# Experts of a vision tower: two slot tiles per round on TensorE, in place of one

## What was changed

TensorE handles tiles in pairs. A round runs the 128-row parts of the first layers of tiles j + 2 and j + 3, then the 64-row remainders of both, then the transposes of tiles j + 4 and j + 5, then the second layers of tiles j and j + 1. `xe_h`, `xe_l` and the PSUM bank of the transposes get two buffers, `hT` and `b1s` four, `xin` six. ScalarE and VectorE take their work in the matching order: ScalarE first copies the tokens of tiles 0 to 3, and then makes the hidden values; VectorE fetches two tiles' weights and then makes two tiles' outputs.

```diff
@@ -51,7 +51,8 @@
 G = TOPK * TILES
 HM = MT // 2
 GC = 6
-XINS = 4
+XINS = 6
+HTS = 4
 VALS = 6
 TOK = 3
 EPS = 1e-5
@@ -184,15 +185,16 @@
 
         area.again()
         front.again()
-        hT = [area.take(HID).rearrange("p (m n) -> p m n", m=MT) for p in range(2)]
+        hT = [t.rearrange("p (m n) -> p m n", m=MT)
+              for t in (area.take(HID), area.take(HID), spare[:, 0:HID], spare[:, HID:2 * HID])]
         xin = [area.take(D) for p in range(XINS)]
         ysum = area.take(D)
         yout = [area.take(D) for p in range(2)]
-        xe_h = area.take(SLOTS)
-        xe_l = area.take(SLOTS)
+        xe_h = [area.take(SLOTS) for p in range(2)]
+        xe_l = [area.take(SLOTS) for p in range(2)]
         w1s_h = [area.take(HID) for p in range(2)]
         w1s_l = [area.take(HID // 2) for p in range(2)]
-        b1s = [area.take(MT) for p in range(2)]
+        b1s = [area.take(MT) for p in range(HTS)]
         b2t = front.take(E * D).rearrange("p (e d) -> p e d", e=E)
         x2 = [front.take(D) for k in range(3)]
         x2T_h = [front.take(128)[0:DA] for k in range(3)]
@@ -267,7 +269,7 @@
         gram = [sx[m][:, 0, 0:HH * XW].rearrange("p (h n) -> p h n", n=XW) for m in range(2)]
         gcls = [bank[2 + m][halves[m], 256:256 + HH * (VA + 1)].rearrange("p (h v) -> p h v", h=HH) for m in range(2)]
         HP = sx
-        XP, YP = bank[0], bank[1:3]
+        XP, YP = (bank[0], bank[3]), bank[1:3]
         P = [sx[k][:, :, 0:HW].rearrange("p t (h n) -> p t h n", n=N) for k in range(2)]
         edges = [bank[3][:, NPATCH * k:NPATCH * (k + 1)] for k in range(2)]
 
@@ -851,33 +853,33 @@
 
             def tokens_out(j):
 
+                p = j % 2
                 act.wait_ge(xe_done, j + 1)
-                if not isinstance(j, int) or j:
-                    act.wait_ge(l1_done, 2 * j)
-                act.copy(xe_h, XP[:, 0:SLOTS]).then_inc(xe_ok, 1)
+                if j >= 2:
+                    act.wait_ge(l1_done, 2 * j - 2)
+                act.copy(xe_h[p], XP[p][:, 0:SLOTS]).then_inc(xe_ok, 1)
                 for u in range(2):
-                    act.copy(xe_l[DL_ * u:DL_ * (u + 1)], XP[0:DL_, SLOTS:2 * SLOTS]).then_inc(xe_ok, 1)
-
-            def hidden_out(j, p):
-
+                    act.copy(xe_l[p][DL_ * u:DL_ * (u + 1)], XP[p][0:DL_, SLOTS:2 * SLOTS]).then_inc(xe_ok, 1)
+
+            def hidden_out(j):
+
+                p = j % 2
                 act.wait_ge(l1_done, 2 * j + 2)
-                if not isinstance(j, int) or j >= 2:
-                    act.wait_ge(l2_done, j - 1)
+                if j >= HTS:
+                    act.wait_ge(l2_done, j - HTS + 1)
                 for mt in range(MT):
-                    act.activation(hT[p][:, mt, :], HP[p][:, mt // HM, SLOTS * (mt % HM):SLOTS * (mt % HM) + SLOTS],
-                                   ACT.Relu, bias=b1s[p][:, mt:mt + 1], scale=1.0).then_inc(h_ok, 1)
-
-            tokens_out(0)
-            for p in range(2):
-                tokens_out(p + 1)
-                hidden_out(p, p)
-            for jj in range(1, ST // 2 - 1):
-                for p in range(2):
-                    tokens_out(2 * jj + p + 1)
-                    hidden_out(2 * jj + p, p)
-            tokens_out(ST - 1)
-            for p in range(2):
-                hidden_out(ST - 2 + p, p)
+                    act.activation(hT[j % HTS][:, mt, :],
+                                   HP[p][:, mt // HM, SLOTS * (mt % HM):SLOTS * (mt % HM) + SLOTS],
+                                   ACT.Relu, bias=b1s[j % HTS][:, mt:mt + 1], scale=1.0).then_inc(h_ok, 1)
+
+            for j in range(4):
+                tokens_out(j)
+            for j in range(0, ST, 2):
+                hidden_out(j)
+                if j and j + 2 < ST:
+                    tokens_out(j + 2)
+                    tokens_out(j + 3)
+                hidden_out(j + 1)
 
 
         @block.vector
@@ -1391,11 +1393,12 @@
 
                 if not isinstance(j, int) or j >= 2:
                     dve.wait_ge(l1_done, 2 * j - 2)
-                    dve.wait_ge(h_ok, MT * j - MT)
+                if j >= HTS:
+                    dve.wait_ge(h_ok, MT * (j - HTS + 1))
                 e = dve.value_load(texp_i[0:1, bass.ds(j, 1)], min_val=0, max_val=E - 1)
                 dve.tensor_copy(w1s_h[p], w1h[:, bass.ds(e, 1), :].rearrange("p a n -> p (a n)")).then_inc(w1s_ok, 1)
                 dve.tensor_copy(w1s_l[p], w1l[:, bass.ds(e, 1), :].rearrange("p a n -> p (a n)")).then_inc(w1s_ok, 1)
-                dve.tensor_copy(b1s[p], b1t[:, bass.ds(e, 1), :].rearrange("p a m -> p (a m)")).then_inc(w1s_ok, 1)
+                dve.tensor_copy(b1s[j % HTS], b1t[:, bass.ds(e, 1), :].rearrange("p a m -> p (a m)")).then_inc(w1s_ok, 1)
 
             dve.wait_ge(w1_in, 16 * (2 * E + 2))
             dve.wait_ge(b1T_done, 1)
@@ -1433,15 +1436,14 @@
                     dve.wait_ge(add_out, 16 * (j - 1))
                 dve.tensor_scalar(yout[p], ysum, gslot[:, bass.ds(j, 1)], None, ALU.mult).then_inc(y_ok, 1)
 
-            for p in range(2):
-                fetch_w1(p + 2, p)
-                outputs(p, p)
-            for jj in range(1, ST // 2 - 1):
-                for p in range(2):
-                    fetch_w1(2 * jj + p + 2, p)
-                    outputs(2 * jj + p, p)
-            for p in range(2):
-                outputs(ST - 2 + p, p)
+            for j in range(2, 4):
+                fetch_w1(j, j % 2)
+            for j in range(0, ST, 2):
+                if j + 4 < ST:
+                    fetch_w1(j + 4, 0)
+                    fetch_w1(j + 5, 1)
+                outputs(j, 0)
+                outputs(j + 1, 1)
 
 
         @block.tensor
@@ -1808,35 +1810,39 @@
             def expert_of(j):
                 return pe.value_load(texp_i[0:1, bass.ds(j, 1)], min_val=0, max_val=E - 1)
 
-            def transpose_tokens(j, p, nth):
-                pe.wait_ge(get_in[p], 16 * (nth + 1))
-                if not isinstance(j, int) or j:
-                    pe.wait_ge(xe_ok, 3 * j)
-                pe.transpose(XP[:, 0:SLOTS], xin[p][:, 0:DH_], ident[:, :])
-                pe.transpose(XP[0:DL_, SLOTS:2 * SLOTS], xin[p][:, DH_:D], ident[:, :]).then_inc(xe_done, 1)
-
-            def first_layer(j, p):
-                pe.wait_ge(xe_ok, 3 * j + 3)
-                pe.wait_ge(w1s_ok, 3 * j + 3)
-                if not isinstance(j, int) or j >= 2:
-                    pe.wait_ge(h_ok, MT * j - MT)
-                for mt in range(MT):
-                    pe.matmul(HP[p][:, mt // HM, SLOTS * (mt % HM):SLOTS * (mt % HM) + SLOTS],
-                              w1s_h[p][:, SLOTS * mt:SLOTS * mt + SLOTS], xe_h, start=(mt % HM == 0), stop=False)
-                for m in range(HM):
-                    for u in range(2):
-                        last = pe.matmul(HP[p][:, u, SLOTS * m:SLOTS * m + SLOTS],
-                                         w1s_l[p][DL_ * u:DL_ * (u + 1), SLOTS * m:SLOTS * m + SLOTS],
-                                         xe_l[DL_ * u:DL_ * (u + 1)], start=False, stop=(m == HM - 1))
-                        if m == HM - 1:
-                            last.then_inc(l1_done, 1)
+            def transpose_tokens(j):
+                p = j % 2
+                pe.wait_ge(get_in[j % XINS], 16 * (j // XINS + 1))
+                if j >= 2:
+                    pe.wait_ge(xe_ok, 3 * j - 3)
+                pe.transpose(XP[p][:, 0:SLOTS], xin[j % XINS][:, 0:DH_], ident[:, :])
+                pe.transpose(XP[p][0:DL_, SLOTS:2 * SLOTS], xin[j % XINS][:, DH_:D], ident[:, :]).then_inc(xe_done, 1)
+
+            def first_layer_pair(j):
+
+                for p in range(2):
+                    pe.wait_ge(xe_ok, 3 * (j + p) + 3)
+                    pe.wait_ge(w1s_ok, 3 * (j + p) + 3)
+                    if j:
+                        pe.wait_ge(h_ok, MT * (j + p) - MT)
+                    for mt in range(MT):
+                        pe.matmul(HP[p][:, mt // HM, SLOTS * (mt % HM):SLOTS * (mt % HM) + SLOTS],
+                                  w1s_h[p][:, SLOTS * mt:SLOTS * mt + SLOTS], xe_h[p], start=(mt % HM == 0), stop=False)
+                for p in range(2):
+                    for m in range(HM):
+                        for u in range(2):
+                            last = pe.matmul(HP[p][:, u, SLOTS * m:SLOTS * m + SLOTS],
+                                             w1s_l[p][DL_ * u:DL_ * (u + 1), SLOTS * m:SLOTS * m + SLOTS],
+                                             xe_l[p][DL_ * u:DL_ * (u + 1)], start=False, stop=(m == HM - 1))
+                            if m == HM - 1:
+                                last.then_inc(l1_done, 1)
 
             def second_layer(j, p, e):
                 if not isinstance(j, int) or j >= 2:
                     pe.wait_ge(y_ok, j - 1)
                 for mt in range(MT):
                     pe.wait_ge(h_ok, MT * j + 1 + mt)
-                    last = pe.matmul(YP[p][:, 0:D], hT[p][:, mt, :],
```

(31 more changed lines are left out.)

## What the kernel has to compute

```python
TOP_K = 2
def _moe(x, Wg, bg, W1, b1, W2, b2):      # D = 192, E = 8, H = 768; 16 images x 65 tokens = 1040 rows
    logits = x @ Wg + bg
    top_vals, top_idx = jax.lax.top_k(logits, TOP_K)
    gates_k = jax.nn.softmax(top_vals, axis=-1)
    ...
    def body(acc, p):
        W1e, b1e, W2e, b2e, ge = p
        h = jax.nn.relu(flat_x @ W1e + b1e)
        acc = acc + (h @ W2e + b2e) * ge[:, None]
        return (acc, None)
...
h = h + _L0_ffn_ref(_layernorm(h, axis=-1), ...)
```

## Baseline

| | before |
|---|---|
| median of 3 runs | 498.45 us (496.12 to 498.55) |
| the profiled execution's own time | 495.05 us |
| its span in the trace | 493.3 us |
| TensorE matmul, weight load busy | 449.1 us (91%), 363.2 us (74%) |
| VectorE, ScalarE, GpSimd busy | 335.9, 279.0, 252.3 us |
| chain that ended last | PE 37%, DMA 17%, POOL 14%, DVE 14% of the span |
| of that chain, DMA of the adds into `out` | 16% |
| of that chain, GpSimd's line 606 (attention) | 8% |

### Profiler output for the unedited kernel

How to read it: one execution, slowest core, us unless ns; L and a number is a source line. 1 busy time by engine, 2 the same in 40 slices (tenths; PEclk the granted TensorE clock), 3 DMA queues, 4 the chain that set the end, 5 groups by cost and what they waited for, 6 DMA issues and landing times.

```text
span 493.3 us, 21339 instructions
## 1 busy us (share of the span) xinstructions
PE 449.1 (91%) x8723; PEld 363.2 (74%) x8723; DVE 335.9 (68%) x879; ACT 279.0 (57%) x1086; POOL 252.3 (51%) x563
## 2 busy tenths in 40 slices
PE   7998999998997899998999999998778999999991
PEld 6887777776865577676767677776467999999990
DVE  4468887897788878797897978896673433343321
ACT  1356677665686647785677756683204545544550
POOL 3111322305688737886578846884022645655642
PEclk9999999999999999998999999998579999999996
DMA  8429300001000000000000010210101223223322
GB/s 226 160 96 405 150 1 1 2 4 65 4 4 5 5 3 5 21 11 13 5 16 8 21 37 22 72 32 19 34 11 34 41 42 46 39 47 49 42 25 24
DMA packets 14768, 22.77 MB, mean 46 GB/s; under 512 B 4336, under 2 KB 11856, under 8 KB 14544
## 3 DMA queue, kind: packets, MB, share of 16 engines
q1 hardware_dynamic: 9296, 16.48, 10.0%
q0 software_dynamic: 4608, 4.72, 6.7%
q10 hardware_dynamic: 768, 0.21, 0.2%
HBM read 17.35 MB, written 4.06 MB: 43 GB/s over the span
## 4 chain that ended last, share of the span: by engine, by line
PE 37%; DMA 17%; POOL 14%; DVE 14%; issue 10%; ACT 7%; POOLq 0%; DVEq 0%; SPq 0%; ACTq 0%
DMA out<-area,idx_add 16%; POOL area L606 8%; PE sx L1644 7%; PE sx L1661 6%; PE sx L1651 5%; PE sx L1465 3%; POOL edge_s L586 3%; DVE front L965 3%; DVE rmax L962 2%; POOL dot_turn L588 2%; PE duo L1678 2%; PE bank L1621 2%; PE sx L1517 2%; ACT big L729 2%; DMA area<-xp 1%
## 5 line engine op out<-in xcount | busy, mean ns | idle before, releaser
L1644 PEld LDWEIGHTS sx<-area 64*64 64x64 f32 x4608 | 89.9, 135 | 28.0 <-DVE area L1122 6.5
L1644 PE MATMUL sx<-area 64*64 64x65 f32 x4608 | 93.0, 221 | 1.1 <-issue 0.5
L1661 PE MATMUL sx<-spare,outer_l 64*64 64x390 f32 x768 | 89.6, 507 | 0.0
L648 POOL DMA_INDIRECT out<-area,idx_add x24 | 40.4, 1682 | 50.2 <-DMA out<-area,idx_add 25.2
L606 POOL TENSOR_TENSOR area<-area,eye_stay 128x390 f32<-128x390 f32 x48 | 46.3, 975 | 2.0
L1122 DVE SCALAR_TENSOR_TENSOR area<-area,sx 128x780 f32<-128x780 f32 x48 | 45.9, 956 | 0.4
L633 POOL DMA_INDIRECT area<-x_rows,idx_get x24 | 24.7, 1031 | 34.6 <-DVE idx_get L1378 27.6
L867 ACT ACTIVATE area<-sx,area 128x128 f32<-128x128 f32 x144 | 39.7, 375 | 2.4 <-PE sx L1828 1.8
L588 POOL COPY dot_turn<-dot 128x1 f32<-128x1 f32 x144 | 29.2, 203 | 22.0 <-DVE dot L1143 15.4
L857 ACT COPY area<-duo 128x128 f32<-128x128 f32 x24 | 6.4, 265 | 59.3 <-PE duo L1816 59.3
L1621 PE MATMUL bank<-ident,col 64*64 64x64 f32 x384 | 30.5, 227 | 7.9 <-DVE col L1115 4.7
(11 more groups left out here) (325 smaller groups left out, 1046.8 us busy)
## 6 DMA issues: line engine op xcount, KB each, us to landing
w2a<-w SPq DMA_DIRECT2D x1, 4608.0 KB, 14.5
area<-xp SPq DMA_DIRECT2D x8, 384.0 KB, 6.8
big<-w SPq DMA_DIRECT2D x1, 3072.0 KB, 21.9
big<-w SPq DMA_DIRECT2D x16, 96.0 KB, 2.9
front<-b SPq DMA_DIRECT2D x1, 768.0 KB, 4.1
x_rows<-front SPq DMA_DIRECT2D x16, 48.0 KB, 2.3
out<-hid SPq DMA_DIRECT2D x16, 48.0 KB, 2.0
tokw<-tok_w SPq DMA_DIRECT2D x1, 576.0 KB, 5.8
```

Source lines behind the costliest of these rows:

```text
L648: pool.indirect_dma_start(out=out, out_offset=bass.IndirectOffsetOnAxis(ap=idx_add[:, j:j + 1], axis=0), in_=yout[j % 2], in_offset=None, ...
L1644: pe.matmul(P[k][halves[t], u, h, :], src[halves[u], t, h, 0:NPATCH], src[halves[u], t, h, :], start=(h == 0), stop=False)
L1661: last = pe.matmul(P[k][halves[t], u].rearrange("p h n -> p (h n)"), outer_l[k][halves[u], t, :], outer_r[k][halves[u]].rearrange("p h n - ...
```

## On the chip

Slower: a run takes 1.7% more time than it did.

| | before | after |
|---|---|---|
| median | 497.38 us (496.12 to 498.55, 4 runs) | 504.39 us (503.01 to 506.23, 4 runs) |
| ratio | | 1.0169 [1.0126, 1.0213] |
| profiled execution, its span | 495.05, 493.3 us | 504.76, 503.0 us |
| first add into the output, from the span's start | 382.78 us | 389.84 us |
| last add | 487.52 us | 497.24 us |

The change makes the kernel 7.0 us slower in the medians. Up to the experts the two traces agree within 0.25 us: the first first-layer matmul starts at 372.57 us before and at 372.32 us after.

The account below looks back on a forecast made before the run. TensorE bounds the middle, chained adds the end. Start at 387.1 us, ten rounds to 476.2, tile 20's add at 480.1, three adds to 492.9 and 5.8 give a 498.7 us span; predicted time 503.8 us, range 499.5 to 508.0.

Parts of the forecast that it names:

- a later start as the one loss: Start of the experts: the first second layer moves by about 8.2 us, from 378.9 to 387.1 us.
- TensorE is full in the middle: Middle of the experts: TensorE never idles and sets the time, 4.53 us a tile.
- the adds, each waiting for the one before, set the end: End of the experts: adds into the output start 4.23 us apart, and 5.8 us follow the last start.
- The start: Before the first second layer: two more first layers, about 2.4 us each, transposes 0.7 us, TensorE idle some 3 us.
- The deeper gathers bring nothing, as TensorE did not wait for them: Token gathers in the experts: more buffers gain nothing, since TensorE had no wait for tokens; no time counted.
- ten rounds less 1.5: First second layer to tile 20's: ten rounds of 9.06 us, less 0.5 for absent transposes and 1.0 saved on switches.
- Grouped remainders: TensorE's first layers: half the switches between full-height and 64-row matmuls, about 0.1 us a round, 1 us in all.
- The way to a faster kernel that I had named: Experts: no start stall, 0.4 us off each tile, only adds count; 495.8 us; chance of over 0.5% faster 0.06.
- the add of tile 20: End of the experts: it starts 3.9 us behind its own second layer of 476.2 us, at 480.1 us.
- The three adds behind it: End of the experts: three adds at 4.23 to 4.3 us follow tile 20's add, to 492.9 us.
- the last 5.8 us: End of the span: 5.8 us follow the start of the last add, giving a span of 498.7 us.

## Afterwards

### Why the prediction held in direction and size, and which step missed

**Main cause: the first output comes 7 us later.** I had forecast a later start as the one loss, and it is most of it. In the changed kernel four first layers and six tiles' transposes stand ahead of the first second layer, in place of two and three, and TensorE waits 3.07 us for ScalarE, which copies the tokens of tiles 2 and 3 before it makes the hidden values of tile 0. The first add into the output moved from 382.78 to 389.84 us, and the time rose by 7.0 us (504.39 against 497.38). Between the two profiled executions, 9.7 us apart, 7.1 us are lost before the first second layer begins (378.89 and 385.95 us) and 2.6 us from there to the end (114.4 and 117.05 us). The pairs with the first output put back to 381.31 us took 494.73 us, 0.9991 of before. The old kernel with only its first output held back, by 4.25 us, took 3.8 us more (3.15 by the medians). Two versions with pairs and without waits for tokens, one with the early output and one with eight token buffers and its output 7.9 us later, differed by 8.1 us in the medians; the ratios of the late one, 1.0193 and 1.0127 in its two turns, make it 10.0 and 6.7 us.

**Why a late start isn't caught up.** I had said that TensorE is full in the middle and that the adds, each waiting for the one before, set the end. The second held: after the last second layers the adds run on at 4.2 to 4.4 us each in every trace. The first held where no tokens are missing: TensorE then makes a tile in 4.45 to 4.53 us, so either of them has little room. With the old kernel's first output held back, 110.2 us passed from the first add to the span's end, against 110.5 us without the hold. In the Trainium skill, "DMA: Bandwidth & Descriptors", section "Rules for kernel authors", an accumulating DMA reads its destination and writes it later with nothing holding the bytes between, so one has to wait for the earlier one's semaphore. That is why the adds are chained here; no run here took the chain away.

**The start.** I put its shift at 8.2 us, with about 3 us of TensorE idle. It was 7.1 us with 3.07 us idle. The rest, two first layers and three pairs of transposes, was sized 1 us too high. The 2.4 us for a first layer still held its transposes, which I then added again; without them it takes 2.30 us (380.85 to 383.15 us in the kernel before). And one of the three pairs of transposes runs ahead of the first first layer and delayed nothing, as that layer began at 372.32 us, before 372.57.

**The step that missed: "The deeper gathers bring nothing, as TensorE did not wait for them".** True of the old order, wrong as an argument on the new one. A pair needs the tokens of tile j + 5 before it runs the second layer of tile j, and the gather of that tile stands in GpSimd's queue just ahead of the add of tile j - 1, behind the chained adds of the tiles before. In the old order the gather needed before the second layer of tile j stood one add further ahead in that queue. So six buffers were not more than the pairs use up: TensorE's weight loads waited 5.4 us for tokens, where there had been no wait, and rounds took up to 10.35 us in place of 8.94. From the first second layer to that of tile 20 I had reckoned 89.1 us (ten rounds less 1.5); it was 93.7. With eight buffers, which put each gather two adds further ahead, the waits went and the same stretch took 88.9 us (384.10 to 473.03), as reckoned. Of this TensorE gained 4.8 us, but the adds gave back a part: from the first second layer to the span's end two traces of either version differ by 3 to 4 us (117.05 and 116.05 against 113.2 and 113.05), and the medians over all runs by 2.4 us, with intervals that overlap. The missing term made the forecast too small: 5.4 us more, where 7.0 us were measured in the medians and 9.7 between the profiled executions. The span was to be 498.7 us and was 503.0: the start was put 1.1 us too late, the ten rounds 4.6 us too short, and the way from the second layer of tile 20 to its add 0.9 us too short. That the forecast time of 503.8 us lies within 0.6 us of the measured 504.39 is luck in part: it started from a median of 498.45 us, and one more run of before brought that to 497.38, from which the same sum gives 502.7.

**Grouped remainders.** I gave them 0.1 us a round, from no row of a trace. They save twice that: a round without waits took 8.89 us grouped and 9.10 us ungrouped, 2 us over the ten rounds. The way to a faster kernel that I had named asked for 0.4 us off each tile and no stall at the start; it was 0.1 us off each tile, and the stall of 3.07 us came. The Trainium skill, "TensorEngine Tiling (Array Packing)", section "Key Properties", has it that changing the tiling mode drains TensorE. The trace fits this, as a round with one change of mode and back is shorter than one with two, but it shows no drain as such: at the start of the experts 24 remainder instructions in one go take 1.54 us, and 12 by themselves 0.87 us; in steady rounds the 128-row parts, which now follow one another, shrink from 1.43 and 1.54 us to 2.77 us for both, while a gap of some 0.2 us ahead of the transposes, whose cause stays open, takes back what the remainders gain. This gain is real, but at the end it meets the adds: in the version with the early output TensorE starts its last second layer at 477.81 us in place of 480.26 (1.5 of these 2.45 us are its earlier start), and the last add still starts at 486.72 us against 487.52.

**What ends last.** I had the add of tile 20 started by its own second layer, at 480.1 us. That layer began at 479.66 us, from which the 3.9 us that I took would give 483.6, and the add started at 484.48 us, by the chain: from tile 19 (480.23 us) on, each add waited for the one before. The three adds behind it, 4.2 to 4.3 us each, and the last 5.8 us came as forecast.

### What to carry to other kernels

Grouping work by twos on an engine that was already full cost the fill of the pipeline once: count what stands ahead of the first output, and look at whether the last stage can catch up. Here it could not, and 7 us of fill outweighed 2 us of gain. When a group is widened, count prefetch buffers in groups too, and look at what the prefetch queues behind: here a gather in the same queue as chained adds was issued only when they had gone. If the pairs are kept, let the first output leave as early as before; that brought the time back to 0.9991 of the old one. As the adds then end last, they are what I would change next; no run here tried it.

### What the runs showed of the hardware

An indirect add of 128 rows of 192 fp32 holds GpSimd for 1.55 us or more, and from its issue to landing it takes this long (the group of the adds in the kernel after):

```profile
L650 POOL DMA_INDIRECT out<-area,idx_add x24: 1552/1588/1941, 389.8 to 497.2; - x24
...
DMA to landing us min/median/max: 3.4/3.6/5.0
```

So at the end of the stage chained adds usually start 4.2 to 4.4 us apart, and now and then two are over 5 us apart: one add at 445.33 us was followed at 451.12 us. The Trainium skill, "DMA: Bandwidth & Descriptors", section "Anatomy of one DMA — SWDGE (gpsimd) path", puts a fixed 2.0 us on such a DMA, mostly for the write's receipt. By its fit the 98 kB here would give 2.2 us, an estimate; the measured wait is longer, mostly 2.65 to 2.8 us from the end of one add's issue to the start of the next, where no gather stands between, and it is the one to reckon with here.

The same fp32 matmul of 128 x 128 was not equally dear everywhere: 38 instructions in a row took 4.25 us at the full clock, 0.11 us each, while 24 of them ahead of the experts in the kernel before took 4.42 us, 0.18 us each, with a granted clock of 0.62 in the mean from 358 to 363 us. The clock also differs from one execution to the next where the experts begin. Windows of 1 us, TensorE's clock in the third column from the right, the kernel before:

```profile
371.00:372.00 1.00, 0.78 (x4) 0.32 (x3) 1.00 (x4) 0.19 (x2) 0.69 (x2) 0.50 0.26 48
372.00:373.00 1.00, 0.43 (x3) 0.43 (x4) 0.93 (x6) 0.49 (x3) 0.70 (x1) 0.98 0.35 62
```

and the old kernel with its output held back:

```profile
371.00:372.00 1.00, 0.86 (x4) 0.86 (x5) 0.71 (x5) 0.09 (x1) 0.50 (x1) 0.50 0.41 114
372.00:373.00 1.00, 1.00 (x6) 1.00 (x6) 0.00 (x0) 0.00 (x0) 0.45 (x1) 0.50 0.00 2
```

The half level (1.2 GHz) lasted to 372 us in the one. In the other it lasted to 374 us (the window from 373 has 0.50 too, the next 0.70), and the first first layer's 128-row part took 1.60 us in the one and 2.93 us in the other. From 363 to 367 us, ahead of it, TensorE had been busy for 1.5 us in the one and 1.8 us in the other. So a difference of 1 us or so between two profiled executions need not be the change's.
